# Six-pass products from split operands in the output projection, the last router and the low-rank stage

### What does this kernel compute?

```python
x = x + attention_output @ Wout + bout
xn = (x - mean(x)) / sqrt(var(x) + 1e-5)
logits = xn @ Wr.T + br                        # 8 experts
e = argmax(logits); weight = softmax(logits)[e]
out = x + (weight / 64) * (xn @ A[e].T) @ B[e].T   # rank 64
```

### Which lines change?

Each operand of three kinds of product is split into a high part, which is the value rounded to the type `fp32r` of TensorE, and a low part, the rest. A product is then hi*hi + hi*lo + lo*hi, three matmuls with `fp32r` operands in place of one with float32 operands. The weights are split by GpSimd after its last copy for attention, in the order `out_w`, router and `A`, `B` (only `B` was split before). The rows are split as they leave PSUM: ScalarE's copy writes the high part, and VectorE subtracts it from PSUM for the low part, one more VectorE instruction of 128x512 per batch for the attention output and one for the normalised rows. The normalised rows of the third norm are now written by ScalarE (activation with scale and bias), and VectorE writes the bias, -mean/sigma, in a 128x2 instruction. New names lie in the memory of tensors that are no longer used by then.

```diff
             def project(b):
                 pe.wait_ge(attnT_copied, b + 1)
+                pe.wait_ge(attn_lo_ready, b + 1)
+                pe.wait_ge(w_split, 1)
                 for t in (2 * b, 2 * b + 1):
                     for k in range(KT):
-                        ins = mm(ps[:, OUT_BANKS[b], (t % 2) * DM:(t % 2 + 1) * DM], attnT[:, k, t * P:(t + 1) * P],
-                                 out_w[:, k, :], start=(k == 0 and t % 2 == 0), stop=(k == 1),
-                                 skip_group_check=True)
+                        for n, (rows, weights) in enumerate(((rows_hi, out_hi), (rows_hi, out_lo), (rows_lo, out_hi))):
+                            ins = mm(ps[:, OUT_BANKS[b], (t % 2) * DM:(t % 2 + 1) * DM], rows[:, k, t * P:(t + 1) * P],
+                                     weights[:, k, :], start=(k == 0 and n == 0 and t % 2 == 0),
+                                     stop=(k == 1 and n == 2), skip_group_check=True)
...
# low_rank(t)
+                pe.wait_ge(w_split, 2)
                 for k in range(KT):
-                    ins = mm(ps[:, LOW_BANKS[t % len(LOW_BANKS)], :], xnT[:, k, t * P:(t + 1) * P], a_w[:, k, :],
-                             start=(k == 0), stop=(k == 1))
+                    for n, (rows, weights) in enumerate(((rows_hi, a_hi), (rows_hi, a_lo), (rows_lo, a_hi))):
+                        ins = mm(ps[:, LOW_BANKS[t % len(LOW_BANKS)], :], rows[:, k, t * P:(t + 1) * P], weights[:, k, :],
+                                 start=(k == 0 and n == 0), stop=(k == 1 and n == 2))
...
-            router(2, wr_w, 0)
-            router(2, wr_w, 1)
+            last_router(0)     # the same three products, waits for the rows' low part too
+            last_router(1)
...
# ScalarE
             norm_rstd(2, 0)
             copy_attnT(3)
+            normalise(2, 0)
             norm_rstd(2, 1)
+            normalise(2, 1)
+            copy_xnT(2, 0)
             norm_rstd(2, 2)
-            copy_xnT(2, 0)
+            normalise(2, 2)
             copy_xnT(2, 1)
             norm_rstd(2, 3)
+            normalise(2, 3)
             copy_xnT(2, 2)
             copy_xnT(2, 3)
...
# VectorE
+            def subtract_hi(b, done):
+                tokens = slice(b * L, (b + 1) * L)
+                vec.tensor_tensor(rows_lo[:, :, tokens], ps[:, OUT_BANKS[b], :].rearrange("p (k n) -> p k n", k=KT),
+                                  rows_hi[:, :, tokens], ALU.subtract).then_inc(done, 1)
...
             def after_turn(i):
-                if i == NG + 2:
+                if i == NG:
+                    attn_lo(0)
+                elif i == NG + 1:
+                    attn_lo(1)
+                    attn_lo(2)
+                elif i == NG + 2:
                     dve.wait_ge(bias_added, NB)
                     add_projected(0)
 
             run_turns(nc.vector, attention_turn, after_turn)
             add_projected(1)
-            normalise(2, 0)
+            attn_lo(3)
+            write_shift(2, 0)
             add_projected(2)
-            normalise(2, 1)
+            write_shift(2, 1)
+            xnT_lo(0)
             add_projected(3)
-            normalise(2, 2)
-            normalise(2, 3)
+            write_shift(2, 2)
+            xnT_lo(1)
+            write_shift(2, 3)
+            xnT_lo(2)
+            xnT_lo(3)
...
# GpSimd
+            pool.wait_ge(att_w_loaded, 64)
             pool.wait_ge(last_w_loaded, 64)
+            own.then_wait(pl.tensor_scalar(out_hi, out_w[:], 1.0, 1.0, ALU.mult, ALU.mult))
+            pl.tensor_tensor(out_lo, out_w[:], out_hi, ALU.subtract).then_inc(w_split, 1)
+            pl.tensor_scalar(wr_hi, wr_w[:], 1.0, 1.0, ALU.mult, ALU.mult)
+            own.then_wait(pl.tensor_scalar(a_hi, a_w, 1.0, 1.0, ALU.mult, ALU.mult))
+            pl.tensor_tensor(wr_lo, wr_w[:], wr_hi, ALU.subtract)
+            pl.tensor_tensor(a_lo, a_w, a_hi, ALU.subtract).then_inc(w_split, 1)
```

More of the change, by code:

```diff
@@ L106, in build, with sb_then_f32r @@
         diag_d = sb("diag_d", [P, KT, P])
-        u = sb("u", [P, KT, TOK])
+        def sb_then_f32r(name, then, shape):
+            with nc.sbuf_tensor(name, shape, F32) as first:
+                pass
+            return first, sb(then, shape, F32R)
+        u, rows_hi = sb_then_f32r("u", "rows_hi", [P, KT, TOK])
         delta = sb("delta", [P, KT, TOK])
-        du = sb("du", [P, KT, TOK])
+        du, rows_lo = sb_then_f32r("du", "rows_lo", [P, KT, TOK])
         gate_z = sb("gate_z", [P, KT, TOK])
@@ L135, in build @@
         gu_w = sb("gu_w", [P, NE + 1, KT, 2 * F])
-        down_w = sb("down_w", [P, NE + 1, KT, DM])
+        down_w, split_w = sb_then_f32r("down_w", "split_w", [P, NE + 1, KT, DM])
         upper_bf, ones_bf = sb("upper_bf", [P, P], BF16), sb("ones_bf", [P, P], BF16)
@@ L191, in build @@
         attn = delta
-        attnT = decay
         wr_w, br_row = sb("wr_w", [P, KT, NE]), sb("br_row", [P, NE])
@@ L198, in build @@
         low = drive[:].rearrange("p k (c n) -> p (k c) n", n=HALF)
+        a_hi, a_lo = [split_w[:, 2 * k:2 * k + 2].rearrange("p e k f -> p (e k f)").rearrange("p (k c) -> p k c", k=KT)
+                      for k in range(2)]
+        out_hi, out_lo = split_w[:, 4], split_w[:, 5]
+        wr_hi, wr_lo = [split_w[:, 6 + k, :, 0:NE] for k in range(2)]
         b_hi, b_lo = sb("b_hi", [P, KT * 2, DM], F32R), sb("b_lo", [P, KT * 2, DM], F32R)
@@ L271, in build @@
         k_rotated, q_done, q_rotated = sem("k_rotated"), sem("q_done"), sem("q_rotated")
-        pads_set, built = sem("pads_set"), sem("built")
+        built, attn_lo_ready = sem("built"), sem("attn_lo_ready")
         stack_turned, turnedT_ready = sem("stack_turned"), sem("turnedT_ready")
@@ L286, in build @@
         low_done, low_masked, low_turned = sem("low_done"), sem("low_masked"), sem("low_turned")
-        low_hi_ready, low_lo_ready, b_split = sem("low_hi_ready"), sem("low_lo_ready"), sem("b_split")
+        low_hi_ready, low_lo_ready, w_split = sem("low_hi_ready"), sem("low_lo_ready"), sem("w_split")
         last_done, tile_done = sem("last_done"), sem("tile_done")
@@ L575, in wait_xnT @@
                     pe.wait_ge(xnT_copied[0], 2 + NB * (r - 1) + b + 1)
+                    if r == 2:
+                        pe.wait_ge(xnT_copied[1], 2 + b + 1)
             def router(r, weights, c):
@@ L583, in router, with last_router @@
                              xnT[:, k, c * HALF:(c + 1) * HALF], start=(k == 0), stop=(k == 1))
+                ins.then_inc(logitT_done, 1)
+            def last_router(c):
+                wait_xnT(2, 2 * c)
+                wait_xnT(2, 2 * c + 1)
+                pe.wait_ge(w_split, 2)
+                for k in range(KT):
+                    for n, (weights, rows) in enumerate(((wr_hi, rows_hi), (wr_hi, rows_lo), (wr_lo, rows_hi))):
+                        ins = mm(logitT_ps[:, c * HALF:(c + 1) * HALF], weights[:, k, :],
+                                 rows[:, k, c * HALF:(c + 1) * HALF], start=(k == 0 and n == 0), stop=(k == 1 and n == 2))
                 ins.then_inc(logitT_done, 1)
@@ L909, in high @@
                     pe.wait_ge(logitT_copied, 4)
-                    pe.wait_ge(b_split, 1)
+                    pe.wait_ge(w_split, 3)
                 for c in range(4):
@@ L1057, in copy_xnT @@
                 bank = OUT_BANKS[b] if r == 2 else b
-                nc.scalar.copy(xnT[:, :, b * L:(b + 1) * L], ps[:, bank, :].rearrange("p (k n) -> p k n", k=KT)) \
+                nc.scalar.copy((rows_hi if r == 2 else xnT)[:, :, b * L:(b + 1) * L], ps[:, bank, :].rearrange("p (k n) -> p k n", k=KT)) \
                     .then_inc(xnT_copied[0], 1)
@@ L1111, in normalise @@
             def normalise(r, b):
-                act.wait_ge(shift_done, b + 1)
+                act.wait_ge(shift_done, NB * (r - 1) + b + 1)
                 for t in (2 * b, 2 * b + 1):
@@ L1163, in copy_attnT @@
                 act.wait_ge(attn_turned, b + 1)
-                nc.scalar.copy(attnT[:, :, b * L:(b + 1) * L],
+                nc.scalar.copy(rows_hi[:, :, b * L:(b + 1) * L],
                                ps[:, OUT_BANKS[b], :].rearrange("p (k n) -> p k n", k=KT)) \
@@ L1456, in add_routed, with write_shift @@
                 own.then_wait(vec.tensor_tensor(x_tok[:, tiles, :], x_tok[:, tiles, :], routed[:, tiles, :], ALU.add))
-            def write_shift(b):
-                dve.wait_ge(ln_rstd, NB + b + 1)
+            def write_shift(r, b):
+                dve.wait_ge(ln_rstd, NB * r + b + 1)
                 vec.scalar_tensor_tensor(out=shift[:, 2 * b:2 * b + 2], in0=mean_var[:, 2 * b:2 * b + 2, 0],
@@ L1482, in _ @@
                 if b >= 2:
-                    write_shift(b - 1)
+                    write_shift(1, b - 1)
                 batch_stats(b)
@@ L1486, in _ @@
                     add_shared(NB - 1)
-                    write_shift(0)
-            write_shift(NB - 1)
+                    write_shift(1, 0)
+            write_shift(1, NB - 1)
```

(23 more changed lines are left out.)

### What does the profiler show before the change?

How to read it: one execution, slowest core, us unless ns; L and a number is a source line. 1 busy time by engine, 2 the same in 40 slices (tenths; PEclk the granted TensorE clock), 3 DMA queues, 4 the chain that set the end, 5 groups by cost and what they waited for, 6 DMA issues and landing times.

```text
span 401.3 us, 7207 instructions
## 1 busy us (share of the span) xinstructions
PE 367.3 (92%) x2290; PEld 215.1 (54%) x2290; DVE 281.9 (70%) x505; ACT 246.8 (61%) x451; POOL 202.5 (50%) x337
## 2 busy tenths in 40 slices
PE   5787897989999998999999999999999999889997
PEld 2143454545546444566586645656555555464587
DVE  3989996899999373333346887788777877254545
ACT  4679996999864311222218248888888888734111
POOL 0025899789880067888540847555555552300000
PEclk9857999999999999999999999999999999999999
DMA  7235777767500033221142000000000000000012
GB/s 202 86 114 185 223 247 263 258 210 237 125 25 0 0 127 109 59 75 62 45 132 105 2 0 2 2 2 0 0 0 0 0 2 2 2 0 2 0 37 69
DMA packets 21691, 30.19 MB, mean 75 GB/s; under 512 B 4218, under 2 KB 12066, under 8 KB 21666
## 3 DMA queue, kind: packets, MB, share of 16 engines
q1 hardware_dynamic: 20226, 25.94, 20.5%
q0 software_dynamic: 1440, 3.93, 3.5%
HBM read 25.67 MB, written 4.19 MB: 74 GB/s over the span
## 4 chain that ended last, share of the span: by engine, by line
PE 65%; POOL 9%; ACT 8%; DVE 7%; issue 7%; DMA 2%; SPq 0%; POOLq 0%; ACTq 0%; DVEq 0%
PE ps L800 8%; PE ps L670 7%; PE ps L765 6%; POOL rot L1625 5%; PE ps L753 5%; POOL read L1625 4%; PE ps L786 4%; PE ps L625 4%; PE ps L776 3%; PE ps L890 3%; PE ps L914 3%; PE ps L688 3%; PE ps L604 3%; PE ps L511 2%; ACT gate_z L1005 2%
## 5 line engine op out<-in xcount | busy, mean ns | idle before, releaser
L1495 DVE TENSOR_REDUCE row_max<-ps 128x4 f32<-128x1024 f32 x64 | 78.0, 1222 | 21.8 <-PE ps L765 21.7
L1299 DVE TENSOR_TENSOR_SCAN state<-decay,ps 128x1024 f32<-128x1024 f32 x21 | 47.2, 2269 | 3.0 <-PE ps L497 1.9
L765 PE MATMUL ps<-turnedT 24*128 24x256 f32 x256 | 39.6, 352 | 0.0
L786 PE MATMUL ps<-queryT,turnedT 26*128 26x256 f32 x256 | 32.1, 325 | 5.3 <-ACT drive L1142 2.1
L511 PE MATMUL ps<-read,consts 128*128 128x512 f32 x64 | 32.2, 628 | 3.8 <-POOL read L1625 3.1
L1142 ACT ACTIVATE drive<-ps 128x1024 f32<-128x1024 f32 x32 | 32.8, 1025 | 4.6 <-PE ps L786 3.6
L1142 ACT ACTIVATE state<-ps 128x1024 f32<-128x1024 f32 x32 | 32.8, 1025 | 4.5 <-PE ps L786 3.2
L1005 ACT ACTIVATE gate_z<-rot,b_cols 128x256 f32<-128x256 f32 x80 | 33.8, 493 | 0.0
L765 PEld LDWEIGHTS ps<-turnedT 24*128 24x128 f32 x256 | 20.8, 182 | 19.7 <-issue 10.0
L1719 POOL COPY gu_w<-c_rows 128x64 f32 (+1 forms) x32 | 7.6, 236 | 46.6 <-PE ps L800 46.6
L511 PE MATMUL ps<-rot,consts 128*128 128x512 f32 x64 | 29.9, 594 | 0.3 <-POOL rot L1625 0.3
(11 more groups left out here) (232 smaller groups left out, 849.2 us busy)
## 6 DMA issues: line engine op xcount, KB each, us to landing
c_rows<-bc_saved_rows SPq DMA_DIRECT2D x32, 256.0 KB, 4.2
gu_w<-in_gu_w SPq DMA_DIRECT2D x9, 512.0 KB, 5.1
drive<-bc_saved_rows SPq DMA_DIRECT2D x12, 256.0 KB, 4.7
down_w<-in_down_w SPq DMA_DIRECT2D x9, 256.0 KB, 5.8
x_tok<-in_x SPq DMA_DIRECT2D x1, 1024.0 KB, 6.6
scaled_rows<-decay SPq DMA_DIRECT2D x4, 256.0 KB, 2.2
read<-routed_rows SPq DMA_DIRECT2D x4, 256.0 KB, 3.4
out<-x_tok SPq DMA_DIRECT2D x8, 128.0 KB, 1.7
```

The costliest lines, as they stand in the source:

```text
L765: ins = mm(ps[:, ROW_BANKS[g], j * L:(j + 1) * L], rowsT[rows_of(g, SPLIT), k, j * P:(j + 1) * P], keysT[rows_of(g, SPLIT), k, :], start=T ...
L786: ins = mm(ps[:, 4 + g % 2, j * L:(j + 1) * L], keysT[rows_of(g, SPLIT + 2), k, j * P:(j + 1) * P], queryT[k % 2][rows_of(g, SPLIT + 2), : ...
L1299: vec.tensor_tensor_scan(into, decay_of[i % DECAYS], drive_ps[i % 2], 0.0, ALU.mult, ALU.add) \
L1495: vec.tensor_reduce(row_max[:, k % 2, :, 2 * pair:2 * pair + 2].rearrange("p j g -> p g j"), ps[:, ROW_BANKS[2 * pair]:ROW_BANKS[2 * pair] ...
```

### How fast was the old version?

| | before |
|---|---|
| median of three executions | 402.33 us |
| the profiled execution | 403.3 us |
| its span in the trace | 401.3 us |
| busy in the span: TensorE, VectorE, ScalarE, GpSimd | 367.3, 281.9, 246.8, 202.5 us |
| 356 to 366 us: TensorE, VectorE, ScalarE busy | 9.49, 9.36, 3.64 us of 10 |
| 366 to 377 us: TensorE, VectorE, ScalarE busy | 10.62, 3.69, 2.58 us of 11 |
| 377 to 399 us: TensorE, VectorE, ScalarE busy | 21.75, 12.30, 4.69 us of 22 |
| granted TensorE clock from 350 us on | 1.00 of full speed |

### What happened to the run time?

The edit cost 0.66% of the run time.

The changed kernel is slower: the ratio of its times to those of the kernel before is 1.0066, with a 95% interval of 1.0040 to 1.0092. On 402.33 us that is 405.0 us, 1.6 to 3.7 us more. Over 18 executions each, its median is 406.40 us (402.85 to 411.07) against 402.44 us (401.70 to 404.78). The ratio is formed without disturbed executions; the two medians alone would give 1.0098. The lowest times differ by only 1.15 us: the changed kernel's executions are also much wider spread.

The account below looks back on a forecast made before the run. Two engines bound the end in turn: VectorE feeding norms from about 356 to 366 us, TensorE from 367. Last transpose 4.6 us later, partly offset by cheaper router and low-rank tiles: end about 1.0 later, 403.3 us (401.7 to 405.2).

Parts of the forecast that it names:

- the queue of norms: Third-norm stage: batches pass shift, two ScalarE activations, transpose, copy and subtraction in interleaved in-order programs; last transpose 4.6 us later.
- The products get cheaper: TensorE's chain: one projection (0.5), the router (0.8) and eight low-rank tiles (3.0) take 4.3 us less.
- The stage between the projection and the router gets longer: Third-norm stage: the last transpose of normalised rows moves from 366.2 to about 370.8 us, 4.6 us later.
- two subtractions of the attention output: VectorE, just ahead of a division of the last groups: they hold the last values back by 0.4 us.
- The end comes 1.0 us later: Kernel end: after shorter routers and low-rank tiles the logits come 3.8 us later and the end about 1.0 later.
- The forecast's own terms behind the stage: TensorE after the last transpose: the router saves 0.8 us and eight low-rank tiles save 3.0.
- The way to the other side: Third-norm stage: ScalarE's activations take 0.4 us, queues mesh better, 2 us of delay go: 401.3 us; faster had chance 0.20.
- GpSimd's splits: GpSimd's splitting of operands: it ends some microseconds ahead of their use.
- The subtractions of the normalised rows: VectorE in the third-norm stage: 0.69 us per subtraction, the last step for each normalised batch after its copy.

### Why was the prediction near, and where it missed?

The prediction was that the kernel ends about 1.0 us later, at 403.3 us, because the queue of norms takes longer than the cheaper products save. The direction held. The ratio of 1.0066 gives 405.0 us, just inside the range of 401.7 to 405.2 and 1.7 us above the point; the median of its 18 executions, 406.40 us, lies above the range. Twelve more executions of the same kernel gave a ratio of 1.0046 (1.0007 to 1.0084).

**The main cause of the measured loss is that the third norm's rows are written by ScalarE.** With that move alone on the kernel before, and the order of ScalarE's program that came with it, the kernel took 1.0094 times as long (1.0060 to 1.0128), and the transpose of the fourth and last batch of normalised rows came 2.61 us later. With the norm put back on VectorE and all else of the change kept, the ratio was 1.0001 (0.9965 to 1.0037). ScalarE takes 1.09 us for a batch instead of VectorE's 0.70, and its program also makes 1/sigma and copies the transposes, so the fourth batch's 1/sigma waits behind the third batch's rows and the second batch's copy. With the move alone, the way from the last statistics to that transpose grew from 1.39 to 3.45 us: 0.84 is the slower writing of two batches, and 1.05 the copy, 1/sigma and the shift that now stand between them. No run changed the order alone, so this split is read from one chain. The subtractions of the low parts lengthen the stage too: with the norm on VectorE it was 13.73 us, against 12.05 before and 15.49 in the changed kernel, but the cheaper products made up for that.

Step by step, with times of the execution whose clock held (45.88 us from the first projection to the last addition, 45.10 before):

- *The products get cheaper.* Right in kind, too large in size. A projection of one batch was put at 1.42 us and took 1.63 where it counts, a low-rank tile at 1.35 and took 1.39 (1.72 before), the router at 2.7 and took 1.38 + 1.56 = 2.94 plus 0.2 of waiting for the last subtraction. The sum of the gains was too large: 4.3 us were forecast. Measured were 0.31 for the projection, 0.38 from the fourth transpose to the router's end, and 2.28 for the low-rank tiles: of these only seven lie on the chain, as the first runs while TensorE would wait anyway. That is 3.0 us, of which the 0.31 lies inside the stage of the next step.
- *The stage between the projection and the router gets longer.* Right in kind; the forecast was that the fourth transpose comes 4.6 us later. It came 3.44 us later counted from the first projection (15.49 - 12.05), and the projection itself began 0.37 us later after the start of the last exponentials (2.56 us, 2.19 before), held by two subtractions of the attention output, as forecast (0.4). Together that is 3.8 us: 0.8 too many in the forecast.
- *The end comes 1.0 us later.* With the clock held it is 0.78 + 0.37 = 1.15 us, and the lowest times of 18 executions each differ by the same 1.15 us (402.85 and 401.70). The forecast's own terms behind the stage, 0.8 for the router and 3.0 for the low-rank tiles, give 4.6 - 3.8 = 0.8 us, which it put as about 1.0. Measured were 3.8 - 0.38 - 2.28 = 1.15. The delay was 0.8 us too large and the gains behind it 1.1 us too large; that these errors cancelled was luck.
- *What was missing.* The sum took TensorE at full clock throughout. In the profiled execution TensorE was busy only 1.37 us of the four from 366 to 370 us, and the clock fell there, to 0.50 from 370 to 373 us. The router's twelve matmuls took 427 ns each, 5.13 us in all, and the part from the fourth transpose to the router's end took 6.25 us. In a second execution of the same kernel the clock held, and the part took 3.82. With three idle matmuls put into the gaps it held in both traces (3.81 and 3.83); that they were the reason is not shown. This is a term that the forecast left out: 2.4 us in the execution where it was seen. The changed kernel's excess over 1.15 us fits such falls in part of the executions, but only two of its 30 were traced, so how many had one stays open.
- *The way to the other side*, that ScalarE's activations take 0.4 us each, fell: two took 1.09 us, as in the earlier norm (600 ns mean).
- GpSimd's splits ended ahead of their use, as forecast: `out_w` was split by 348.1 us and first used at 353.8.

The subtractions of the normalised rows were thought to be a large part of the delay. Without them, and with the norm still on ScalarE, the fourth transpose came only 0.83 us earlier: the order of the in-order programs held it, ScalarE's and, ahead of it, TensorE's last projection behind the first transpose.

### What carries over to other kernels?

Work moved off a busy engine onto an idle one can still lose: what matters is also what the other engine's in-order program does between the input and the result, here a copy, two small activations and another batch's rows. Try each part of a mixed change alone: here the split products with the norm left on VectorE took 44.14 us from the first projection to the last addition where the kernel before took 45.10, and the moved norm gave more than that back. Its whole time was still not shown to be shorter (ratio 1.0001, 0.9965 to 1.0037). When a change opens idle gaps ahead of matmuls, look at the granted clock of the stretch behind them, and in more than one trace.

### What did the hardware show that was not expected?

The clock fell in one execution and held in another, at the same program and the same gaps; what decides it is not shown. Two traces of the changed kernel had the same waits ahead of the last two transposes (1.00 and 1.73 us) to the hundredth; in one the clock was then 0.50 from 370 to 373 us and 0.60 from 373 to 376, in the other 1.00. The kernel with only the norm moved idled 1.57 us ahead of the last transpose and kept 1.00; the changed kernel without the subtractions of normalised rows idled 1.57 us there as well, and its clock was 0.73 from 366 to 370 us.

A good part of the spread of all these kernels, the one before too, may lie at the other end: from 20 to 40 us the granted clock was 0.64 in the trace of before and 0.73 and 0.74 in the two of the changed kernel, in code that the change does not touch. Over the whole span, the executions of before with a mean clock of 0.987 took about 402 us and those with 0.970 about 406 us, so single executions of these kernels cannot be compared at the level of 1 us.
